# Recurrent stage: low part of batch 1, scales and last scans at other places of VectorE's order; attention mask in one operation; moments copied by ScalarE

## What was changed

In the recurrent stage the low part of batch 1 is made by VectorE, the scales of batches 4 to 7 are made one step earlier, and in the last steps the moments of batch 5 and the residual halves of batch 6 come after the scans. TensorE multiplies ones 20 times after the output product of batch 6. GpSimd's constants of the light phase are made after the last `norm`, in other memory. The attention mask for the denominators is one operation. In heavy phase 0 ScalarE copies the moments of batches 0 to 4.

```diff
@@ attention, VectorE
-                for h in range(KC):
-                    nc.vector.tensor_scalar(w.r[:, h, P:], att.heads[:, :], vk[:, h * 256 + P:h * 256 + P + 1], None, ALU.mult).then_inc(s.a_r, 1)
+                nc.vector.tensor_tensor(w.r[:, :, P:], vk[:, :].rearrange("p (h e) -> p h e", h=KC)[:, :, P:P + 1].broadcast_to([P, KC, HH]),
+                                        att.heads[:, :].unsqueeze(1).broadcast_to([P, KC, HH]), ALU.mult).then_inc(s.a_r, 1)
@@ heavy phase 0
+def keep_moments(nc, act, b, g, step):
+    wait_apart(act, g.loaded, step, b * ROW_STEPS + 2 * T)
+    nc.scalar.activation(g.moments[:, bass.ds(b * T, T), :], g.ln_b.mv[:, :, :], ACT.Copy).then_inc(step, 1)
...
                 gelu(b, 2)
                 gelu(b, 3)
+                if f == 0 and prev2 and more:
+                    keep_moments(nc, act, b - 2, g, s.b_mom)
...
-                    row_moments(nc, v, b, g, s.b_mom)
+                    row_moments(nc, v, b, g, s.b_mom, kept_here=False)
...
                 if hawk_ln is not None and more and not more2:
+                    v.wait_ge(s.b_mom, B // 2 * ROW_STEPS)
                     hawk_variances(nc, v, 0, g, hawk_ln, sh.h_ln3)
@@ light phase, GpSimd (the same instructions, moved into constants())
             for b in range(B):
                 if b + 3 < B:
                     norm(b + 3)
+                if b + 3 == B:
+                    constants()
                 lo_gelu(b)
@@ recurrent stage, TensorE
                 if last:
                     output(i - 1)
+                if is_last(i):
+                    keep_clock(nc, g, tp[0], 20)
@@ recurrent stage, ScalarE
-                if isinstance(b, int) and b == 1:
+                if isinstance(b, int) and b == 0:
                     hawk_root(nc, act, 1, g, ln, s.h_ln3, s.h_sd3)
@@ recurrent stage, VectorE
-                if is_last(b):
+                if is_last(b) or isinstance(b, int) and b == 1:
                     v.wait_ge(s.h_clo, KH * b)
...
                 elif tail and mid:
                     residual(i - 2)
-                    ffn_moments(nc, v, i - 2, g, w.xp, s.h_ffn)
+                    if not is_last(i):
+                        ffn_moments(nc, v, i - 2, g, w.xp, s.h_ffn)
                 if last:
                     scans(i - 1, 1 - par)
                 if is_last(i):
                     hi_z(i - 1)
                     split_z(i - 1)
-                    residual(i - 1, (0,))
-                    ffn_half(nc, v, i - 1, 0, g, w.xp, s.h_ffn)
+                    ffn_moments(nc, v, i - 2, g, w.xp, s.h_ffn)
...
                 if tail and last and not mid:
-                    residual(i - 2, (1,))
-                    ffn_half(nc, v, i - 2, 1, g, w.xp, s.h_ffn)
+                    for half in (0, 1):
+                        residual(i - 2, (half,))
+                        ffn_half(nc, v, i - 2, half, g, w.xp, s.h_ffn)
...
-                if isinstance(i, int) and i == 1:
+                if isinstance(i, int) and i == 0:
                     hawk_scales(nc, v, 1, g, ln, s.h_ln3, s.h_sd3)
@@ recurrent stage, GpSimd
-                if first and not is_last(i + 1):
+                if first and not is_last(i + 1) and not (isinstance(i, int) and i == 0):
                     for j in range(KH):
                         wait_apart(pool, g.loaded, s.h_chi, KH * (i + 1) + j + 1)
                         nc.gpsimd.tensor_tensor(w.xc_l[:, j, :], w.xc[:, 1 - par, j, :], w.xc_h[:, j, :].bitcast(F32), ALU.subtract).then_inc(s.h_clo, 1)
```

More of the change, by code:

```diff
@@ L317, in mix @@
             def mix(b):
-                pe.wait_ge(s.a_r, 3 * (b + 1))
+                pe.wait_ge(s.a_r, 2 * (b + 1))
                 pe.wait_ge(s.a_pi, T * b)
@@ L690, in ffn_half, with row_moments @@
     v.wait_ge(step, n + HALF_STEPS)
-def row_moments(nc, v, b, g, step):
+def row_moments(nc, v, b, g, step, kept_here=True):
     u = g.ln_b
@@ L701, in row_moments @@
         nc.vector.bn_aggr(u.mv[:, t, :], u.st[:, t, :]).then_inc(step, 1)
-    v.wait_ge(step, base + 2 * T)
-    nc.vector.tensor_copy(g.moments[:, bass.ds(b * T, T), :], u.mv[:, :, :]).then_inc(step, 1)
-    wait_apart(v, g.loaded, step, base + ROW_STEPS)
+    if kept_here:
+        v.wait_ge(step, base + 2 * T)
+        nc.vector.tensor_copy(g.moments[:, bass.ds(b * T, T), :], u.mv[:, :, :]).then_inc(step, 1)
+        wait_apart(v, g.loaded, step, base + ROW_STEPS)
+def keep_moments(nc, act, b, g, step):
+    wait_apart(act, g.loaded, step, b * ROW_STEPS + 2 * T)
+    nc.scalar.activation(g.moments[:, bass.ds(b * T, T), :], g.ln_b.mv[:, :, :], ACT.Copy).then_inc(step, 1)
 def ffn_scales(nc, v, f, part, g, w, step, root):
@@ L778, in light_phase @@
         gh = w.gh
-        count = kept.ind[:, :].bitcast(U32)
+        count = kept.keys[:, 2, :].bitcast(U32)
         scale = tensors(ctx, nc, f"s{f}_", **{n: ([P, B * T], F32) for n in "ve sd r c d e q rstd".split()})
@@ L886, in _ @@
             sp.dma_start(kept.keys[:, 1, :], key_rows[1].partition_broadcast(P)).then_inc(r.r_next, 16)
+            sp.wait_ge(r.r_const, CONSTS * (f + 1))
             for b in range(2, B):
@@ L997, in _ @@
             v.wait_ge(r.r_step, base + 3)
-            v.wait_ge(r.r_const, CONSTS * (f + 1))
+            v.wait_ge(r.r_const, CONSTS * f + 2)
             for i in range(WINDOWS):
@@ L1052, in _ @@
             nc.gpsimd.memset(w.u0[:, :], float(np.exp(LOG_U0))).then_inc(r.r_const, 1)
[L1053 to L1065, removed]
+            def constants():
+                pool.iota(count[:, :], [[1, N]], base=0, channel_multiplier=0).then_inc(r.r_const, 1)
+                pool.wait_ge(r.r_const, CONSTS * f + 3)
+                nc.gpsimd.tensor_copy(kept.tokens[:, :], count[:, :]).then_inc(r.r_const, 1)
+                pool.wait_ge(r.r_const, CONSTS * f + 4)
+                pool.iota(count[:, 0:SLOTS], [[P, SLOTS]], base=0, channel_multiplier=1).then_inc(r.r_const, 1)
+                pool.iota(count[:, SLOTS:SLOTS + B], [[N, B]], base=0, channel_multiplier=0).then_inc(r.r_const, 1)
+                pool.wait_ge(r.r_const, CONSTS * f + 6)
+                nc.gpsimd.tensor_copy(kept.slots[:, :], count[:, 0:SLOTS]).then_inc(r.r_const, 1)
+                nc.gpsimd.tensor_copy(kept.firsts[:, :], count[:, SLOTS:SLOTS + B]).then_inc(r.r_const, 1)
+                nc.gpsimd.memset(kept.tie[:, :], 0.0).then_inc(r.r_tie, 1)
+                pool.wait_ge(r.r_tie, 2 * f + 1)
+                pool.affine_select(out=kept.tie[:, :], in_=kept.tie[:, :], compare_op=ALU.is_ge, fill=-TIE, base=-(T - 1) * P,
+                                   pattern=[[1, TIE_COLS]], channel_multiplier=-1).then_inc(r.r_tie, 1)
```

## The computation

```python
x = x + attention(layernorm(x))     # y = (q @ (v_pad^T k)) / denominator, per head of 8
x = x + routed_ffn(layernorm(x))    # light FFN for all rows, heavy FFN for 256 rows a batch, found by 50 routing steps
x = x + recurrence(layernorm(x))
x = x + routed_ffn(layernorm(x))

# recurrence
gi = x @ input_w.T                              # 256 -> 2 * 384
gate, xh = split(gi)
xh = causal_conv(xh, conv_w, 4 taps) + conv_b
forget, inp = split(xh @ gates_w.T + gates_b)   # 384 -> 2 * 384
alpha = exp(-8 * softplus(forget_base) * sigmoid(forget))
xi = sqrt(1 - alpha ** 2) * sigmoid(inp) * xh
h = scan(h = alpha * h + xi)                    # along the 512 rows of a batch
out = (gelu(gate) * h) @ output_w.T
```

## Where the time went without the edit

| what | us |
|---|---|
| median of 3 runs (796.46 to 800.26) | 797.55 |
| the profiled execution | 798.91 |
| its span in the trace | 797.2 |
| TensorE busy (matmul) | 676.2 |
| VectorE busy | 647.5 |
| ScalarE busy | 473.9 |
| GpSimd busy | 362.6 |

### Profiler output for the unedited kernel

How to read it: one execution, slowest core, us unless ns; L and a number is a source line. 1 busy time by engine, 2 the same in 40 slices (tenths; PEclk the granted TensorE clock), 3 DMA queues, 4 the chain that set the end, 5 groups by cost and what they waited for, 6 DMA issues and landing times. The chain is left out here.

```text
span 797.2 us, 13265 instructions
## 1 busy us (share of the span) xinstructions
PE 676.2 (85%) x4212; PEld 596.5 (75%) x4212; DVE 647.5 (81%) x1543; ACT 473.9 (59%) x872; POOL 362.6 (45%) x282
## 2 busy tenths in 40 slices
PE   3999999937889999989987999998863587899997
PEld 2787778836778998987766877877753476899996
DVE  5778888689875898769488999999978988679864
ACT  4544333217964555646857788887841697455553
POOL 4833443028823645622245326534431792365650
PEclk9999999977979999999998999999986698999999
DMA  8111000003221221211000000000000223123334
GB/s 332 78 60 60 0 0 0 1 0 106 105 95 31 69 89 63 91 44 40 0 1 0 1 2 0 0 0 1 1 0 0 100 85 106 42 68 119 119 119 147
DMA packets 27985, 43.40 MB, mean 54 GB/s; under 512 B 2256, under 2 KB 22736, under 8 KB 27296
## 3 DMA queue, kind: packets, MB, share of 16 engines
q1 hardware_dynamic: 24816, 34.64, 12.4%
q0 software_dynamic: 2976, 8.13, 3.1%
q10 hardware_dynamic: 144, 0.02, 0.0%
HBM read 26.23 MB, written 16.55 MB: 54 GB/s over the span
## 5 line engine op out<-in xcount | busy, mean ns | idle before, releaser
L1326 ACT ACTIVATE h_gh<-h_hid,g_vec 128x256 fp32r<-128x256 f32 x128 | 61.2, 478 | 87.1 <-PE h_hid L87 87.1
L1901 POOL TENSOR_TENSOR h_si<-h_si,h_xc 128x512 f32<-128x512 f32 x21 | 35.3, 1703 | 102.1 <-ACT h_si L1686 102.1
L971 DVE SCALAR_TENSOR_TENSOR k_ind<-l_exp,l_u,l_kth 8x512 f32<-8x512 f32 x100 | 73.9, 739 | 4.7 <-ACT l_exp L921 1.2
L87 PE MATMUL h_hid<-h_yg_h,g_w_h 128*128 128x256 f32 x256 | 74.6, 292 | 1.0 <-DVE h_yg_l L1373 1.0
L87 PE MATMUL h_acc<-g_w_h,h_gh 128*128 128x256 f32 x256 | 72.6, 284 | 2.3 <-DVE h_gl L1381 2.3
L1381 DVE TENSOR_TENSOR h_gl<-h_hid,h_gh 128x512 fp32r<-128x512 f32 x64 | 43.7, 686 | 35.9 <-ACT h_hid L1327 34.5
L87 PE MATMUL h_acc<-g_w_l,h_gh 128*128 128x256 f32 x256 | 72.7, 284 | 0.0
L87 PE MATMUL h_acc<-g_w_h,h_gl 128*128 128x256 f32 x256 | 72.6, 284 | 0.0
L87 PE MATMUL h_hid<-h_yg_h,g_w_l 128*128 128x256 f32 x256 | 72.1, 282 | 0.0
L87 PE MATMUL h_hid<-h_yg_l,g_w_h 128*128 128x256 f32 x256 | 72.0, 281 | 0.0
L1143 POOL DMA_INDIRECT k_y<-tokens,k_to_gather x32 | 34.9, 1092 | 76.4 <-issue 45.9
(11 more groups left out here) (349 smaller groups left out, 2305.1 us busy)
## 6 DMA issues: line engine op xcount, KB each, us to landing
tokens<-k_y SPq DMA_DIRECT2D x16, 512.0 KB, 2.8
k_keys<-tokens SPq DMA_DIRECT2D x13, 512.0 KB, 3.8
k_keys<-key_rows SPq DMA_DIRECT2D x14, 256.0 KB, 4.4
out<-g_x SPq DMA_DIRECT2D x7, 512.0 KB, 3.6
g_x<-in_x SPq DMA_DIRECT2D x2, 1536.0 KB, 12.7
raw_ff<-in_w SPq DMA_DIRECT2D x2, 1152.0 KB, 17.7
raw_ff<-in_gw SPq DMA_DIRECT2D x1, 1152.0 KB, 5.1
g_x<-in_x SPq DMA_DIRECT2D x2, 512.0 KB, 5.2
```

The lines of the kernel that those rows point to most:

```text
L87: mm = nc.tensor.matmul(out, st, mv, start=first and n == 0, stop=last and n == len(flat) - 1, skip_group_check=True)
L971: nc.vector.scalar_tensor_tensor(junk, exps, u, w.kth[:, 0:1].broadcast_to([B, N]), ALU.min, ALU.mult, accum_out=w.u[:, (j + 1) % 2:(j + 1 ...
L1326: nc.scalar.activation(w.gh[:, p, u % 2, :], whole, ACT.Gelu, bias=g.b1[:, u:u + 1])
L1901: nc.gpsimd.tensor_tensor(w.si[:, j, :], w.si[:, j, :], w.xc[:, par, j, :], ALU.mult).then_inc(s.h_m1, 1)
```

## Expected

TensorE was taken to pace the recurrent stage's middle, chains of short VectorE, ScalarE and GpSimd steps its ends. Gains 8 + 5 + 2 + 1 = 16 us, less 1.5: 797.5 - 14.5 = 783 us, range 776 to 790.

## Measured

Faster: a run takes 1.3% less time than it did.

The kernel after takes 788.77 us (median of 4 runs, 787.5 to 789.33) against 798.9 us (4 runs, 796.46 to 803.0) of the kernel before on the same chip: ratio 0.9866, 95% interval 0.984 to 0.9891, so it is faster by 1.1 to 1.6%.

The account below looks back on a forecast made before the run.

Parts of the forecast that it names:

- GpSimd's constants: Openings of both light phases: constants moved out no longer stretch VectorE's tiny operations; about 1 us a phase, 2 us.
- the tail: Last batches of the recurrent stage: scans of batch 6 and ScalarE's decay of batch 7 about 4.4 us earlier; 5 us net.
- the copies by ScalarE: Heavy phase 0: moments copied by ScalarE come to nothing either way.
- the head: Start of the recurrent stage: first scan about 3.7 us earlier, earlier scales free another 3.5 to 5 us; 8 us.
- the mask: Attention: one mask operation for two saves about 0.15 us in each of 8 batches, 1 us.
- the allowance of 1.5 us: Whole kernel: 1.5 us taken off the 16 us of summed gains for pieces that overlap.
- strongest way to a slower kernel: ScalarE's moment copy delays gelus, 20 clock-keeping products delay the last output, head's gain lost: 802 us; slower 2%.

## Looking back

### Why the forecast range held and which of its steps failed

The forecast was 783 us within 776 to 790, from 16 us of gains less 1.5; the kernel took 788.77. The direction and the range were right, the gain was 10.1 us where 14.5 were forecast. That the total stayed within the range is in part luck: the tail fell 4 to 4.5 us short and the copies by ScalarE cost 2.5 us, while the head gave 0.9 us and the mask 0.6 us more than forecast, and the allowance of 1.5 us stood for something else.

**The main cause of the gain is the head of the recurrent stage, 8.9 us of 10.7.** The forecast gave it 8 us in two links. First: the low part of batch 1 moved from GpSimd (3.78 us) into 10.03 us in which VectorE was idle, so that GpSimd began the first scan inputs sooner. With this part alone the kernel took 795.97 us (ratio 0.9965) and the stretch from the cast of batch 1 to the first scan of batch 5 shrank by 3.7 us, as forecast. Second: the scales of the later batches moved out of step 1, where ScalarE had waited 3.52 us for them and TensorE 5.1 us behind ScalarE. With this part alone the kernel took 795.58 us (ratio 0.9956) and the same stretch shrank by 5.4 us, forecast as 3.5 to 5. Together they gave 8.9 us. About 0.7 us of this goes with TensorE's clock, which the forecast did not mention: behind its long pause it was granted 0.50 for 6.8 us before, and 1.00 after. The later batches run at a steady 28.1 us each in both kernels, so the lead was neither lost nor increased.

**The step that failed is the tail: "5 us net", measured 0.5.** The forecast let the scans of batch 6 start 4.4 us earlier and let the moments of batch 5 fill the 4.37 us wait for the output product. The first was right in kind but missized: against the first scan of batch 5 they start 2.7 us earlier (24.16 us after it, 26.88 before), after a new wait of 3.00 us, since GpSimd began their inputs 1.6 us later than taken (22.73 us after that scan, 21.17 before). This lateness goes with TensorE, whose granted clock fell to 0.50 for 3.4 us early in the tail of the kernel after and not of the kernel before: GpSimd began at 22.7 us in all five traces with that fall, one of them with the old order, and at 21.2 in all three without. The next link was worth less still: ScalarE's decay of batch 7 was to gain as much as the scans, but the last scan of batch 6 ended only 0.8 us earlier. The deeper error was to add up waits removed on a chain where VectorE was nearly saturated: it was busy for 55.85 of 64.18 us, so at unchanged durations any order of the same work could save only a part of 8.33 us of idle time. The new order took 2.86 us of it, and VectorE's own instructions grew by 2.36 us, of which 1.90 because the first scan and its product now ran beside GpSimd's multiplications: 2.20 us for a scan that takes 1.22 alone, 1.61 for a product that takes 0.69. With the old tail put back the stretch took 64.20 us against 63.68; in the kernel before with only the scales moved, which has the old order too and in which the clock fell as in the kernel after, it took 64.82. So the new order is worth 0.5 us, or 1.1 us where the clock behaved alike. When the scans were made to wait 2.47 us longer, clear of GpSimd, the stretch grew by only 0.59 us. By the Trainium skill (SBUF — State Buffer, section "SBUF: two separate sides") a VectorE operation with two inputs in SBUF and a GpSimd operation that reads SBUF lock each other out of a shared pair of ports for a whole instruction; the durations here agree, as the added 0.98 and 0.92 us are less than one multiplication of GpSimd (1.58 us on average).

**The 20 products that were to keep TensorE's clock did nothing.** Without them the tail took 63.69 us against 63.68. They ended 4.7 us before the last output product, which ran at a granted clock of 0.50 with them and without.

**GpSimd's constants: 2 us in sum, as forecast, but not 1 and 1.** They cost 1.9 us in the second light phase, whose opening took 6.68 us in place of 8.55, in every trace with the change, and 8.55 in every one without. In the first light phase the stretch to the routing keys shrank from 52.84 to 52.60 us; there the constants had met only one of VectorE's small operations (0.42 us in place of 0.19).

**The attention mask: forecast 1 us, 1.6 us seen.** VectorE reached light phase 0 at 174.34 us before and at 172.78 after; over all traces at 174.2 to 177.0 us with the old mask and at 172.6 to 175.0 with the new. That spread arises ahead of batch 2. From the mask of batch 2 to that of batch 7 VectorE takes 90.7 to 90.8 us in the three traces with the old mask and 89.7 to 89.8 in the five with the new, 0.19 us less for each batch: the two operations took 0.38 us in all, the one takes 0.19. In eight batches that is 1.5 us. The row of the new mask:

```profile
65.63 0.19 DVE L464 TENSOR_TENSOR a_r<-a_vk,att_heads 128x32 f32<-128x32 f32 x1 [0.74 <-DVE g_x L500]
```

**The moments copied by ScalarE: forecast as nothing, in fact a loss.** ScalarE waited 24.9 us in all for VectorE's aggregates (the means and variances that it was to copy), with gelus queued behind. Up to batch 6 the new place gained 1.05 us, as VectorE was spared copies of up to 1.8 us. Then a gelu ahead of two table loads came late, and a copy that waited 7.66 us held back the first gelu of batch 7 by 7.9 us. Batch 7 begins 98.75 to 98.81 us after batch 0 in the four kernels with the copy on ScalarE, and 96.28 to 96.35 us in the four with it on VectorE: a loss of 2.5 us. The profiled pair shows only 0.8 us (143.04 against 142.24), because the kernel before lost 1.7 us more in the rest of the phase, beside a fall of TensorE's clock. The forecast had named this wait as its strongest way to a slower kernel; it is real, but under a third of what the head gave. With the copies back on VectorE the whole kernel took 788.11 us, a difference from 788.77 that those runs can't confirm.

**The last 1.6 us are open.** From the first routing step of light phase 1 to the end the kernel after took 175.85 us, before 174.24. Traces with the constants in their old place had 174.2 to 175.1 us, those with the new place 174.8 to 176.5. These overlap, and no run separated them. In this pair the loss lies at batch 4 of the last heavy phase, which begins 50.63 us after batch 0 where it was 48.65: TensorE waited 2.3 us for the rows that GpSimd's transfer gathers, 0.3 before. The other four kernels with the new place waited 0.3 to 2.1 us there, the other two with the old place 0.41 and 0.45. The 1.5 us taken off in the forecast for parts that overlap had no ground in the head, where the parts add: 9.05 us apart, 8.91 together.

### What to carry to other kernels

Moving work pays in full where the receiving engine is truly idle and the work stood ahead of a chain (the head: 8.9 us for moves that removed no work). Where the engine that is reordered is itself nearly full, sum its idle time in the stretch first: as long as its operations take the same time, that is the ceiling of any new order, and an order that lets it run beside an engine it contends with pays part of it back. And before a small copy is given to another engine, look at what that engine does right after it: a copy of 0.21 us that has to wait for its source holds up everything in its queue. When two traces are compared stage by stage, compare TensorE's granted clock there too: with the order unchanged the tail took 0.6 us more where it fell.

### What the runs showed of the hardware

- VectorE and GpSimd slow each other down operation by operation, and small operations suffer most: a 128x16 product of the scales took 0.17 us when GpSimd was not multiplying and 1.22 us when it was, and a copy of 128x8 numbers 0.17 to 1.78 us. The statistics were not slowed: four of them took 1.41 us in both orders, beside GpSimd too (before at 571.55 us, with GpSimd multiplying from 571.40 to 575.19).
- The stages of this kernel repeat from execution to execution to 0.02 us where only the compute engines take part and TensorE's clock behaves alike: the tail took 63.68, 63.67 and 63.69 us in three kernels with the new order, and 64.18, 64.20 and 64.20 in three with the old. A fourth with the old order, in which the granted clock was 0.50 for 3.4 us early in the tail, took 64.82. Small effects are better read from a stage than from the total.
- After the same pause of TensorE of 2.3 us, at the same place of the tail, the granted clock fell to 0.50 in five of eight traces and stayed at 1.00 in three. Of eight traces of heavy phase 0 it never fell in two, and was low for 3.4 to 10.2 us in the others.
- A clock of 1.00 at TensorE was lost over an idle time of 4.7 us; the first matmuls after it ran at 0.50.
